# Gathered rows of a routed slot: turned by a transposing DMA from f16 halves, in place of four TensorE products

**Profile.** One profiled execution on the slowest core, in us unless ns is written; L12 is line 12 of the kernel. 1 busy time (PEld: TensorE's weight loads), 2 busy tenths in 40 slices (PEclk: granted clock), 3 DMA queues, 4 the chain that ended last, 5 costly groups with the idle time before them and its releaser, 6 DMA issues.

```text
span 1595.3 us, 26790 instructions
## 1 busy us (share of the span) xinstructions
PE 1516.4 (95%) x8356; PEld 825.5 (52%) x8357; DVE 816.4 (51%) x1534; ACT 595.9 (37%) x898; POOL 413.8 (26%) x446
## 2 busy tenths in 40 slices
PE   4999988999999999998999999899889999999998
PEld 2444434444444444443456666566556666666653
DVE  6677677755443566666244444344334444444435
ACT  4676566643222443331133333233223333333321
POOL 0000000000000006547024444344434444444410
PEclk8999999999999999998999999999999999999999
DMA  6115444458654554102255645786964664444444
GB/s 208 41 53 175 173 153 142 154 202 311 221 182 159 200 173 150 48 28 77 75 158 85 147 85 85 196 209 147 283 179 83 133 162 85 81 85 84 79 86 158
DMA packets 84389, 220.79 MB, mean 138 GB/s; under 512 B 11893, under 2 KB 12917, under 8 KB 83305
## 3 DMA queue, kind: packets, MB, share of 16 engines
q1 hardware_dynamic: 56232, 161.15, 29.5%
q0 software_dynamic: 28096, 58.84, 20.4%
HBM read 140.16 MB, written 79.79 MB: 138 GB/s over the span
## 4 chain that ended last, share of the span: by engine, by line
PE 78%; DMA 9%; DVE 7%; ACT 4%; issue 2%; POOLq 1%; POOL 0%; DVEq 0%; ACTq 0%
PE ring L668 24%; PE ring L777 20%; PE downs L679 16%; PE downs L796 11%; DMA sums_at<-rows,pair_now 8%; PE ring L766 2%; PE ring L786 2%; PE ring L711 1%; DVE stats L1141 1%; DVE tmp L1199 1%; ACT rows L906 1%; DVE acc L1520 1%; PE ring L688 0%; DVE weights L1133 0%; ACT weights L932 0%
## 5 line engine op out<-in xcount | busy, mean ns | idle before, releaser
L668 PE MATMUL ring<-xt,weights 128*128 128x512 f16 x2016 | 464.1, 388 | 18.7 <-DVE tmp L1199 15.8
L777 PE MATMUL ring<-weights,moe 128*128 x2664 | 416.3, 313 | 1.7 <-POOLq L621 1.1
L668 PEld LDWEIGHTS ring<-xt,weights 128*128 128x128 f16 x2016 | 199.9, 100 | 263.3 <-issue 20.4
L777 PEld LDWEIGHTS ring<-weights,moe 128*128 128x128 f16 x2664 | 260.1, 98 | 131.1 <-issue 3.8
L679 PE MATMUL downs<-weights,hidden 128*128 128x512 f16 x1392 | 313.8, 379 | 0.9 <-DVE acc L1520 0.9
L590 POOL DMA_INDIRECT place_at<-pair_i,table_i x96 | 97.6, 1016 | 614.9 <-DVE table_i L1330 586.8
L796 PE MATMUL downs<-weights,moe 128*128 x999 | 237.0, 383 | 16.7 <-DVE moe L1416 16.7
L679 PEld LDWEIGHTS downs<-weights,hidden 128*128 128x128 f16 x1392 | 136.0, 98 | 165.5 <-issue 1.7
L631 POOL DMA_INDIRECT sums_at<-rows,pair_now x111 | 177.5, 1599 | 146.9 <-ACT rows L979 110.8
L1416 DVE TENSOR_TENSOR moe<-ring,moe 128x384 f16<-128x384 f32 x111 | 61.9, 558 | 246.1 <-ACT moe L972 246.1
L796 PEld LDWEIGHTS downs<-weights,moe 128*128 128x128 f16 x999 | 98.4, 99 | 113.2 <-issue 21.9
(11 more groups left out here) (187 smaller groups left out, 1160.4 us busy)
## 6 DMA issues: line engine op xcount, KB each, us to landing
staged<-w_moe SPq DMA_DIRECT2D x64, 544.0 KB, 4.8
e_split<-moe SPq DMA_DIRECT2D x64, 544.0 KB, 3.4
weights<-e_split SPq DMA_DIRECT2D x16, 1408.0 KB, 7.5
weights<-e_split SPq DMA_DIRECT2D x16, 768.0 KB, 6.8
staged<-w_mlp SPq DMA_DIRECT2D x8, 1024.0 KB, 6.0
staged<-w_mix SPq DMA_DIRECT2D x8, 768.0 KB, 5.3
staged<-b_moe SPq DMA_DIRECT2D x16, 352.0 KB, 8.3
rows<-x SPq DMA_DIRECT2D x4, 1024.0 KB, 7.6
```

Of the source, the lines that this page charges most:

```text
L668: mm = pe.matmul(ring[:, 2 * slot + m, :], w_of(pw, w0, P), rows_t(px, k), start=(k == 0 and n == 0), stop=(k == KD - 1 and n == 2))
L777: mm = pe.matmul(ring[:, m, 0:HE], xs[:, i % 2, px, k * P:(k + 1) * P], expert(j, (2 * k + m) * HE, HE, pw), start=(k == 0 and n == 0), st ...
```

**Starting point.**

- median of 3 runs: 1593.85 us (1592.38 to 1593.87)
- profiled execution, its own time / span: 1596.95 / 1595.3 us
- TensorE matmul busy: 1516.4 us, 95%
- VectorE, ScalarE, GpSimd busy: 51%, 37%, 26%
- 1000 to 1175 us (expert weights load): TensorE 158.95 us busy, DMA engines 0.80
- 1265 to 1295 us (expert weights load): TensorE 28.58 us busy, DMA engines 0.87
- 1350 to 1400 us (no weights load): TensorE 50.00 us busy, DMA engines 0.46
- scatter, issue to landing, 1115 to 1165 us: median 7.7 us of 7

**Computes.**

```python
xf = x.reshape(-1, 512)                      # 2048 tokens, after the layer norm
probs = softmax(xf @ gate_w.T)
_, idx = top_k(probs + gate_b, 6)            # cw: weight of each chosen expert, 0 elsewhere
for e in range(16):
    h = silu(xf @ w1[e].T + b1[e]) * (xf @ w3[e].T + b3[e])   # H = 352
    y = y + cw[:, e:e+1] * (h @ w2[e].T + b2[e])
z = silu(xf @ ws1.T + bs1) * (xf @ ws3.T + bs3) @ ws2.T + bs2 # shared expert
out = x + y + z
```

**Patch.** The final rows are split into f16 halves before they are stored: ScalarE makes the high half and VectorE the low half, so that `f_rows` holds 1024 f16 (2 KB again) a row. A gather brings both halves. One transposing DMA a slot, issued by ScalarE, turns the 128x1024 f16 of the gathered rows into the eight 128x128 blocks that the up-products read; it is issued two slots ahead, with four buffers for the rows and four for the turned rows. The four TensorE products of the turn, the ScalarE copy and the VectorE subtraction of each slot go. `hid` and `ga` move to another part of SBUF, and `yout` with them.

```diff
-PEELED = 1
-FIRST = 6
+PEELED = 2
+FIRST = 13
+TURNS = 4
+TURNED_AHEAD = 2
...
-    f_rows = nc.dram_tensor("f_rows", [T + P, D], F32, kind="Internal").ap()
+    f_rows = nc.dram_tensor("f_rows", [T + P, 2 * D], F16, kind="Internal").ap()
...
 def gather(s, i, free):
...
-                    pool.wait_ge(r_xt, free)
+                    pool.wait_ge(x_turned[i % TURNS], free)
...
                 pool.indirect_dma_start(
-                    xrow[:, i % 2, :], None, f_rows,
+                    xrow[:, i % TURNS, :], None, f_rows,
...
 # TensorE
-            def slot_rows(s, i, landed):
-
-                pe.wait_ge(rows_loaded[i % 2], landed)
-                for k in range(KD):
-                    tr = pe.transpose(ring[:, 2, k * P:(k + 1) * P], xrow[:, i % 2, k * P:(k + 1) * P], ident[:])
-                tr.then_inc(r_xt, 1)
...
-                pe.wait_ge(r_xs, s + 1)
+                pe.wait_ge(x_turned[i % TURNS], turned)
...
-                            mm = pe.matmul(ring[:, m, 0:HE], xs[:, i % 2, px, k * P:(k + 1) * P],
+                            mm = pe.matmul(ring[:, m, 0:HE], xs[:, i % TURNS, px * KD + k, :],
...
 # ScalarE
-            def slot_rows(s, i):
-
-                act.wait_ge(r_xt, s + 1)
-                act.activation(xs[:, i % 2, 0, :], ring[:, 2, :], ACT.Copy).then_inc(r_xhi, 1)
+            def turn_rows(s, i, landed, free):
+
+                act.wait_ge(rows_loaded[i % TURNS], landed)
+                if free is not None:
+                    act.wait_ge(r_up, free)
+                act.sem_inc(turning, 1)
+                act.dma_start_transpose(xs[:, i % TURNS], xrow[:, i % TURNS, :]).then_inc(x_turned[i % TURNS], 16)
...
                 slot_hidden(s - 1, i - 1)
                 slot_silu(s)
-                    slot_rows(s + 1, i + 1)
+                ahead, j = s + TURNED_AHEAD, i + TURNED_AHEAD
+                    turn_rows(ahead, j, t * (PAIRS * 16 // TURNS) + 16 * (j // TURNS + 1), s + (TURNED_AHEAD - TURNS + 1))
...
                 slot_sums(s - 1, i - 1, free)
...
                         centered(acc[:, b], nat, small[:, 4, :], small[:, 5, :]).then_inc(final_ready, 1)
+                        act.wait_ge(final_ready, b + 1)
+                        act.activation(frow[:, :, 0, :], nat, ACT.Copy).then_inc(f_high, 1)
...
 # VectorE
-                dve.tensor_tensor(xs[:, i % 2, 1, :], ring[:, 2, :], xs[:, i % 2, 0, :], ALU.subtract
-                                  ).then_inc(r_xs, 1)
...
+                        dve.wait_ge(f_high, step[1] + 1)
+                        dve.tensor_tensor(frow[:, :, 1, :], nat, frow[:, :, 0, :], ALU.subtract).then_inc(f_low, 1)
```

More of the change, by code:

```diff
@@ L140, in plan @@
         steps += after[n]
-    steps += down(ahead - 2) + [("RT", 0)] + down(ahead - 1) + [("RU", 0), ("RT", 1)]
+    steps += down(ahead - 2) + down(ahead - 1) + [("RU", 0)]
     tail = [("RH", N_SLOTS - 1), ("U", ahead, None), ("RD", N_SLOTS - 1), ("U", ahead + 1, None)]
@@ L260, in layer @@
         piece = moe[:].rearrange("p (i a n) -> p i a n", i=2, a=2)
-        xs = moe[:, 0:4 * D].rearrange("p (i a n) -> p i a n", i=2, a=2)
-        hid = moe[:, 4 * D:4 * D + 4 * HP].rearrange("p (i a n) -> p i a n", i=2, a=2)
-        ga = moe[:, 4 * D + 4 * HP:4 * D + 4 * HP + 2 * HE].bitcast(F32)
+        xs = moe[:, 0:TURNS * 2 * D].rearrange("p (i c n) -> p i c n", i=TURNS, c=2 * KD)
+        at_hid = EBUFS * 2 * HE
+        hid = spare[:, at_hid:at_hid + 2 * HP].bitcast(F16).rearrange("p (i a n) -> p i a n", i=2, a=2)
+        ga = spare[:, at_hid + 2 * HP:at_hid + 2 * HP + HE]
         un = h32[:, 0:HP]
-        xrow, yout = rows[:, 0, 0:2], rows[:, 0, 2:4]
+        frow = rows[:, 0].rearrange("p t n -> p (t n)").bitcast(F16).rearrange("p (t a n) -> p t a n", t=NT, a=2)
+        xrow, yout = frow.rearrange("p t a n -> p t (a n)"), rows[:, 1, 2:4]
         tokens = rows[:, 1].rearrange("p t n -> p (t n)").bitcast(I32)[:, 0:2 * COLUMNS].rearrange("p (q a) -> p q a",
@@ L277, in layer @@
         w_loaded = [sem(f"w_loaded{i}") for i in range(2)]
-        rows_loaded = [sem(f"rows_loaded{i}") for i in range(2)]
+        rows_loaded = [sem(f"rows_loaded{i}") for i in range(TURNS)]
+        x_turned = [sem(f"x_turned{i}") for i in range(TURNS)]
+        turning = sem("turning")
         sums_loaded = [sem(f"sums_loaded{i}") for i in range(2)]
@@ L294, in layer @@
         y_stored = [sem(f"y_stored{i}") for i in range(2)]
-        r_xt = sem("r_xt")
-        r_xhi = sem("r_xhi")
-        r_xs = sem("r_xs")
         up_here = sem("up_here")
@@ L321, in layer @@
         final_ready = sem("final_ready")
+        f_high = sem("f_high")
+        f_low = sem("f_low")
         gate_high = sem("gate_high")
@@ L451, in store_f @@
             def store_f(b):
-                sp.wait_ge(final_ready, b + 1)
-                sp.dma_start(f_rows[b * TB:(b + 1) * TB, :].rearrange("(t p) d -> p t d", p=P), nat
+                sp.wait_ge(f_low, b + 1)
+                sp.dma_start(f_rows[b * TB:(b + 1) * TB, :].rearrange("(t p) d -> p t d", p=P), xrow
                              ).then_inc(stored, 16)
@@ L461, in clear_sums @@
                 sp.dma_start(sums_at[T:T + P, :], zeros[:, 0:D]).then_inc(zeroed, 16)
-                sp.dma_start(f_rows[T:T + P, :], zeros[:, 0:D]).then_inc(zeroed, 16)
+                sp.dma_start(f_rows[T:T + P, :], zeros[:, 0:D].bitcast(F16)).then_inc(zeroed, 16)
             def load_table():
@@ L595, in _ @@
             pool.wait_ge(filled, 2 * t_item(2, NB - 1, 1) + 2)
+            pool.wait_ge(f_low, NB)
             pool.wait_ge(stored, 16 * NB)
@@ L611, in gather @@
                 pool.indirect_dma_start(
-                    xrow[:, i % 2, :], None, f_rows,
+                    xrow[:, i % TURNS, :], None, f_rows,
                     bass.IndirectOffsetOnAxis(ap=pair_now[:, i % PAIRS, 0:1].bitcast(U32), axis=0)
-                    ).then_inc(rows_loaded[i % 2], 16)
+                    ).then_inc(rows_loaded[i % TURNS], 16)
             def weights_here(s):
@@ L640, in _ @@
             for s in range(FIRST):
-                gather(s, s, s - 1 if s >= 2 else None)
+                gather(s, s, 16 * (s // TURNS) if s >= TURNS else None)
                 if s >= 1:
@@ L647, in _ @@
                 for i in range(FIRST, FIRST + PAIRS):
-                    gather(t * PAIRS + i, i, t * PAIRS + (i - 1))
+                    gather(t * PAIRS + i, i, t * (PAIRS * 16 // TURNS) + 16 * (i // TURNS))
                     weights_here(t * PAIRS + (i - 1))
@@ L652, in _ @@
                 if s < N_SLOTS:
-                    gather(s, s, s - 1)
+                    gather(s, s, 16 * (s // TURNS))
                 if s - 1 < N_SLOTS:
@@ L760, in buffer_of, with slot_up @@
                 return pe.snap(slot_buffer[i % 2], min_val=0, max_val=EBUFS - 1)
-            def slot_rows(s, i, landed):
-                pe.wait_ge(rows_loaded[i % 2], landed)
-                for k in range(KD):
-                    tr = pe.transpose(ring[:, 2, k * P:(k + 1) * P], xrow[:, i % 2, k * P:(k + 1) * P], ident[:])
-                tr.then_inc(r_xt, 1)
-            def slot_up(s, i):
+            def slot_up(s, i, turned):
                 j = buffer_of(i)
                 pe.wait_ge(up_here, s + 1)
-                pe.wait_ge(r_xs, s + 1)
+                pe.wait_ge(x_turned[i % TURNS], turned)
                 for m, done in enumerate((r_gate, r_up)):
@@ L799, in slot_down, with slot @@
                 mm.then_inc(r_dn, 1)
-            def slot(s, i, landed):
+            def slot(s, i, turned):
                 slot_hidden(s - 1)
-                slot_up(s, i)
-                if landed is not None:
-                    slot_rows(s + 1, i + 1, landed)
+                slot_up(s, i, turned)
                 slot_down(s - 1, i - 1)
-                if landed is not None:
+                if not isinstance(s, int) or s + 1 < N_SLOTS:
                     load_buffer(s + 1, i + 1)
@@ L856, in walk @@
                         tr.then_inc(filled, 1)
[L857 to L861, removed]
                     elif kind == "RU":
+                        pe.wait_ge(freed, N_ITEMS)
                         pe.wait_ge(slot_loaded, 16)
                         load_buffer(0, 0)
-                        slot_up(0, 0)
+                        slot_up(0, 0, 16)
                         load_buffer(1, 1)
@@ L876, in _ @@
             for s in range(1, FIRST):
-                slot(s, s, 16 * ((s + 1) // 2 + 1))
+                slot(s, s, 16 * (s // TURNS + 1))
             with pe.Fori(0, LOOPED // PAIRS) as t:
                 for i in range(FIRST, FIRST + PAIRS):
-                    slot(t * PAIRS + i, i, t * (PAIRS * 8) + 16 * ((i + 1) // 2 + 1))
+                    slot(t * PAIRS + i, i, t * (PAIRS * 16 // TURNS) + 16 * (i // TURNS + 1))
             for s in range(FIRST + LOOPED, N_SLOTS):
-                slot(s, s, 16 * ((s + 1) // 2 + 1) if s + 1 < N_SLOTS else None)
```

(33 more changed lines are left out.)

**Outcome.** Change in run time: +2.2%.

The changed kernel took 1633.58 us, median of 4 runs (1619.58 to 1652.84), against 1593.12 us (4 runs, 1589.29 to 1593.87): a ratio of 1.0225, 95% interval 1.0177 to 1.0274. That is slower by about 40 us. The ratio leaves out the longest of the four runs, which lies over 1.5% above the fastest; the other three have a median of 1627.39 us, 34 us above the kernel before. Its runs scatter over 2%, those of the kernel before over 0.3%. The profiled execution took 1627.39 us with a span of 1625.7 us, 30.4 us above the span before.

A forecast was written before the change was run, and what follows sets the result against it. The prediction took the routed section to be bound in turn by TensorE and its chain of scatters. Its sum was 1594 - 0 + 22, about 1616 us, range 1550 to 1720.

The forecast's parts named there:

- The light slots: Routed slots away from weight loads: scatter landing in 5.5 us sets a 6.3 us period, giving back the 0.6 us saved.
- The transfer's load: Added transposing transfer of 256 KB in every routed slot: assumed a third of gather and scatter's engine time together.
- TensorE's saving: Routed slots: without the four turning products TensorE needs 5.69 us instead of 6.29 us, 0.60 us less a slot.
- The loaded slots: Some 28 routed slots while expert weights load: saving worth nothing, 0.8 us more each, +22 us.
- The halves of the final rows: Final rows split on ScalarE and VectorE: should hide under TensorE, adding nothing to the sum.
- The other side: Routed section: scatters stay at 4.8 us, some 79 slots save 0.6 us each, about 1550 us; chance of faster 0.36.

**Why the prediction was right on the side and wrong in its terms.**

The prediction said 1616 us, slower; measured were 1633.58 us, slower and inside the range. It was right that the loss comes from DMA engines which are full while expert weights load. Four of its terms were wrong, and they partly cancelled: that the number came near is luck.

- **The main cause.** A transposing transfer in flight beside the load of an expert's weights slows the other transfers of the core as well as itself. With a plain copy of the same 256 KB in its place, the changed kernel took 1576.1 us; with the transposing transfer it took 1633.6 us. That difference of 57.5 us is more than the whole loss of 40 us. With the transposing transfers kept and the weight loads of the later experts cut to under a tenth of their columns, it took 1537.5 us. Both partners are needed: over 5.85 us for each of the 110 steps from slot to slot (a slot is 128 rows of one expert), the steps took 23 us more with the loads alone, 1 us more with the transposing transfers alone, and 90 us more with both. In the kernel before, with transposing transfers added that nobody waits for, a scatter (the transfer that adds a slot's results to the sums) took 20.2 us beside a load and the kernel 1664.9 us, so it is the slowing of the others and not only the wait for turned rows.
- **The light slots**, those with no weight load beside them, were to stay at 6.3 us, as the scatter would land in 5.5 us and set the pace. They ran at 5.85 us: the scatter's median was 4.9 us there against 4.8 us before. The transfer's load was even taken too low. It was put at a third of gather and scatter together, which is 1.0 us of all 16 engines (they took 47.5% of them at 6.29 us a slot before); it took 1.44 us where hardly any weights loaded. What was wrong is what it does to a scatter: at 0.78 busy it did not slow it.
- **TensorE's saving** was put at 0.60 us a slot from the busy time of the four turning products. The period fell from 6.29 to 5.85 us, 0.44 us. The trace of the kernel before had this number, as the start of the turning products and that of the down-products behind them:

```profile
1201.74 0.60 PE L766 MATMUL ring<-ident,rows 128*128 128x128 f32 x4
1202.18 2.11 PE L796 MATMUL downs<-weights,moe 128*128 x9
```

- **The loaded slots** were to lose 22 us, 0.8 us on each of 28 slots, by slower scatters. What the 110 steps took over their undisturbed period grew from 25 to 90 us, so 65 us, and it came in few and large pieces: eight steps of 11 to 19.5 us hold 78 of the 90. The slower scatters were named, their size was missed by a factor of three, and the wait for turned rows in these slots, 60.7 us of TensorE's time in ten waits, was not in the sum.
- **The halves of the final rows** were to hide under TensorE. Added alone to the kernel before, they cost 13.7 us. ScalarE's copy (1.91 us) and, behind it, VectorE's subtraction (2.29 us) for each batch stand ahead of the work that frees PSUM, the memory that TensorE writes into; at one batch TensorE waited 7.9 us instead of 3.1 us. That VectorE was 51% and ScalarE 37% busy said nothing of their place in the order.
- **The other side**, about 1550 us if transposes fell into gaps of the queues, is what the light slots did.

In the two profiled executions the terms are: 110 times 0.44 = 48 us won, 65 us lost beside weight loads, 13 us lost before the routed slots, 30 us in all. Forecast were 0, 22 and 0.

The medians of the runs, against 1591.2 us for the kernel before in the same series, price it step by step: +13.7 us for the halves alone; -41.1 us from there to the changed kernel without any transfer for the turn (1563.7 us); +12.4 us for 256 KB more a slot as plain bytes; +57.5 us for their transposing. Each is the difference of two neighbouring runs, so that they end at the measured time is no check of them; the last is taken from a series in which the kernel before took 1593.1 us.

The long waits also cost clock. After TensorE had stood idle for 11.3 us, to 1147 us, the 24 up-products took 5.92 us instead of 3.74 us, and from 1132 to 1150 us the granted clock was 0.66 on average, between its two levels of 1.2 and 2.4 GHz.

The Trainium skill, page Advanced Engine Details and Errata, section X-Bar Transpose (TRN2), says that "TRN2 transpose DMAs are as fast as regular DMAs". This case disagrees: for the same bytes a transposing transfer took 1.70 us of all 16 engines (1.44 us with hardly any weight load) against 0.70 us for a plain copy, and away from loads it landed in 4.0 us (where it was added to the kernel before) against 2.4 us for the plain copy in the changed kernel.

The Trainium skill, page DMA: Bandwidth & Descriptors, section Issuing engines are not separate DMA queues, says that transfers from all issuing engines run on the same 16 engines and interleave. The trace agrees: with one transfer issued by ScalarE and one by SyncE in flight, one of GpSimd's took 20.2 us, and 5.0 us where SyncE's was missing.

Open stays why the rate falls so far. In the stretch from 1132 to 1150 us the engines were recorded as fully busy (1.08) at 160 GB/s, against 345 GB/s at 1.01 with a plain copy. A transposing packet took 0.110 us of an engine there and 0.022 us away from loads, a packet of the plain copy 0.08 us in both places. But a transposing transfer also comes in 1056 packets and the copy in 144, and no run copies plainly in as many small packets, so whether the turning or the small packets do it is not shown. It was also not settled what a transposing transfer kept away from the loads by order would give, nor what an earlier landing of the turned rows would: with the transfer issued three slots ahead instead of two, TensorE waited no more for turned rows, but ScalarE now stood waiting for gathers, and the kernel took 1645.0 us.

**What to carry to other kernels.**

Price a transposing DMA at the stretch where bulk loads are in flight, not by its bytes or its behaviour alone: here it was nearly free beside gathers and scatters (1 us over 110 slots), and with weight loads it cost 57 us more than a plain copy. When work is taken off the bounding engine by a new data format, look at where that format is made: two short operations a batch ahead of a PSUM release cost 13.7 us, a third of the 41.1 us that leaving the turn off TensorE gained. And read what a removed operation gives from its start to the start of the next one on its engine (here 0.44 us, which came out), not from its busy time (0.60 us).

**What was not expected of the hardware.**

- A transposing transfer and a weight load in flight together: 160 GB/s at full engines, where with a plain copy in its place they moved 281 and 345 GB/s; GB/s in 40 slices of the changed kernel from 1132 to 1150 us fall as low as 32:

```profile
GB/s 100 113 113 113 123 133 176 109 109 132 63 48 53 48 32 126 121 149 167 141 149 146 176 114 77 82 279 346 324 351 352 312 206 277 238 241 119 89 170 179
```

- The kernel before, slower by 40 us with the change, was slower by 72 us with transposing transfers merely added, although TensorE leaves them more room there (6.29 us a slot). A part of it is the issue of the transfer, which held ScalarE for up to 7.64 us at a load.
- The run-to-run scatter rose with it: 0.3 to 0.5% before, 2% in the changed kernel, 0.2% with the loads cut.
